# Routed tiles of two sizes, and a first stage with the variance by wide products

## What was changed

The routed stage still has 23 tiles, but 19 have 256 rows and the last 4 have 128. An expert whose rows leave an odd half tile puts it into one of the four small tiles, as long as there are any. The table of experts and rows is worked out in two parts: the 19 first, and the 4 after the splits of the first tile's weights. For a small tile, products of the first layer have 128 columns instead of 256, and the second layer, the transposes, the activations and the scatters do half.

In the first stage the variance comes from two products with a matrix of 1/256 into a whole 128x512 bank, so that every partition holds it; ScalarE takes the root, VectorE the reciprocal, on 128x512. The products that spread the scale over the partitions (`prep_scale`) go. Group 0 is brought to its first layer ahead of group 1, whose variance, root, normalization and router now lie between the first layer's first units.

```diff
-TILES = (TOKENS * CHOICES + EXPERTS2 * (TILE - 1)) // TILE
+SINGLES = 4
+HALF_TILES = (TOKENS * CHOICES + EXPERTS2 * (P - 1)) // P
+PAIRS = max((HALF_TILES - odd) // 2 + max(0, odd - SINGLES) for odd in range(EXPERTS2 + 1))
+TILES = PAIRS + SINGLES
...
+def subs_of(t):
+    return SUBS if t < PAIRS else 1
+
+
+def subs_through(t):
+    return sum(subs_of(i) for i in range(t % 2, t + 1, 2))
...
-        PREPARED_FROM = {2: 3, 3: 13}
+        PREPARED_FROM = {2: 4, 3: 13}
...
-            with sp.Fori(1, (TILES - PEELED) // XT) as i:
+            with sp.Fori(1, (TILES - PEELED) // XT - 1) as i:
                 for j in range(XT):
                     load_tile(XT * i + PEELED + j, (PEELED + j) % XT, 2 * i + (PEELED + j) // 2 - 1)
-
-            sp.wait_ge(added[0], 16 * SUBS * (TILES - TILES // 2))
-            sp.wait_ge(added[1], 16 * SUBS * (TILES // 2))
+            sp.wait_ge(experts_done, 2)
+            sp.wait_ge(tiles_done, 2)
+            for t in range(PAIRS, TILES):
+                load_tile(t, t % XT, t // 2 - 1, 1)
...
             def deviation(g):
-                act.wait_ge(inv_done, g + 1)
-                act.activation(rstd[:, g % 2, :], rstd[:, g % 2, :], ACT.Sqrt).then_inc(rstd_done, 1)
+                act.wait_ge(var_ready, g + 1)
+                act.activation(spread_of[g % 2], prep_banks(g)[0][:, :], ACT.Sqrt, bias=ln_eps).then_inc(root_done, 1)
...
+            act.wait_ge(eps_set, 1)
+            deviation(0)
             mask_part(2)
-            deviation(0)
+            split_hi(0, 0, 0)
+            normed(0)
+            split_hi(0, 0, 2)
+            split_hi(0, 0, 1)
             x_high(2)
             cond_w_high(2)
-            split_hi(0, 0, 0)
-            normed(0)
+            blocks_off(0)
             squares(1)
-            split_hi(0, 0, 2)
-            deviation(1)
-            blocks_off(0)
-            split_hi(0, 0, 1)
-            normed(1)
             split_hi(0, 0, 3)
...
-                    if t == 3:
+                    if t == 0:
+                        deviation(1)
+                    if t == 1:
+                        normed(1)
+                    if t == 4:
...
-            def inverse(g):
-                A = prep_banks(g)[0]
-                dve.wait_ge(var_ready, g + 1)
-                link(dve.tensor_scalar(rstd[:, g % 2, :], A[:, 0:GT], LN_EPS, None, ALU.add))
-                dve.reciprocal(rstd[:, g % 2, :], rstd[:, g % 2, :]).then_inc(inv_done, 1)
-
             def normed(g):
-                B = prep_banks(g)[1]
-                dve.wait_ge(rstd_ready, g + 1)
+                spread = spread_of[g % 2]
+                dve.wait_ge(root_done, g + 1)
+                dve.reciprocal(spread, spread).then_inc(inv_done, 1)
+                dve.wait_ge(inv_done, g + 1)
                 for c in range(DC):
-                    dve.tensor_tensor(Y[:, c, cols(g)], Y[:, c, cols(g)], B[:, :], ALU.mult).then_inc(normed_done, 1)
+                    dve.tensor_tensor(Y[:, c, cols(g)], Y[:, c, cols(g)], spread, ALU.mult).then_inc(normed_done, 1)
...
-            inverse(0)
-            x_low(2)
+            normed(0)
             conditioned(1)
-            normed(0)
+            normed_low(0)
+            split_lo(0, 0, 0)
+            dve.wait_ge(root_set, 2)
+            top_blocks(0)
             centred(1)
-            split_lo(0, 0, 0)
-            normed_low(0)
-            dve.wait_ge(root_set, 2)
-            inverse(1)
-            top_blocks(0)
-            cond_w_low(2)
             split_lo(0, 0, 2)
-            normed(1)
-            split_lo(0, 0, 1)
...
+                        x_low(2)
+                    if t == 1:
+                        normed(1)
+                    if t == 2:
+                        cond_w_low(2)
+                        split_lo(0, 0, 1)
+                    if t == 3:
                         top_blocks(1)
...
+            link(dve.tensor_scalar(r_half, r_end, -float(P), None, ALU.add))
+            link(dve.tensor_tensor(r_cmp, r_half.unsqueeze(2).to_broadcast([P, E8, 8]),
+                                   con[:, C_TILE_ROWS:C_TILE_ROWS + 8].unsqueeze(1).to_broadcast([P, E8, 8]), ALU.is_gt))
+            link(dve.tensor_reduce(r_full, r_cmp, AX_X, ALU.add))
+            link(dve.tensor_tensor(r_odd, r_tiles, r_full, ALU.subtract))
+            link(dve.tensor_tensor_scan(r_alone, ones_w[:, 0:E8], r_odd, 0.0, ALU.mult, ALU.add))
+            link(dve.scalar_tensor_tensor(r_alone, r_alone, float(SINGLES), r_odd, ALU.is_le, ALU.mult))
+            link(dve.tensor_tensor(r_tiles, r_tiles, r_alone, ALU.subtract))
+
+            def spread(count, first, n, base):
+
+                link(dve.tensor_tensor_scan(r_end, ones_w[:, 0:E8], count, 0.0, ALU.mult, ALU.add))
+                link(dve.tensor_tensor(r_begin, r_end, count, ALU.subtract))
+                past, own, rows_at = (a[:, first:first + n, :] for a in (r_past, r_own, r_from))
+                iota_t = con[:, C_IOTA:C_IOTA + n].unsqueeze(2).to_broadcast([P, n, E8])
+                dve.tensor_tensor(past, r_end.unsqueeze(1).to_broadcast([P, n, E8]), iota_t, ALU.is_le)
+                link(dve.tensor_tensor(own, r_begin.unsqueeze(1).to_broadcast([P, n, E8]), iota_t, ALU.is_le))
+                link(dve.tensor_reduce(r_te[:, first:first + n], past, AX_X, ALU.add))
+                link(dve.tensor_scalar(r_te[:, first:first + n], r_te[:, first:first + n], float(E8 - 1), None, ALU.min))
+                dve.tensor_copy(te_sb[:, first:first + n], r_te[:, first:first + n]).then_inc(experts_done, 1)
+                dve.tensor_tensor(own, own, past, ALU.subtract)
+                link(dve.scalar_tensor_tensor(r_begin, r_begin, -float(TILE), base, ALU.mult, ALU.add))
+                link(dve.tensor_tensor(rows_at, con[:, C_TILE_ROWS:C_TILE_ROWS + n].unsqueeze(2).to_broadcast([P, n, E8]),
+                                       r_begin.unsqueeze(1).to_broadcast([P, n, E8]), ALU.add))
+                link(dve.tensor_tensor(own, own, rows_at, ALU.mult))
+                link(dve.tensor_reduce(r_base[:, first:first + n], own, AX_X, ALU.add))
+                link(dve.scalar_tensor_tensor(r_base[:, first:first + n], past[:, :, E8 - 1], float(EXPERTS2 * TOKENS),
+                                              r_base[:, first:first + n], ALU.mult, ALU.add))
+                dve.tensor_copy(te_sb[:, TE + first:TE + first + n], r_base[:, first:first + n]).then_inc(tiles_done, 1)
+
+            spread(r_tiles, 0, PAIRS, con[:, C_PLACE:C_PLACE + E8])
             for q in range(QUARTERS):
                 split_lo(W_MO, 0, q)
-
-            def tokens_lo(t, slot):
+            link(dve.scalar_tensor_tensor(r_full, r_full, float(TILE), con[:, C_PLACE:C_PLACE + E8], ALU.mult, ALU.add))
+            spread(r_alone, PAIRS, SINGLES, r_full)
...
+            for t in range(PAIRS - 2, TILES):
+                pool.wait_ge(added[1 - t % 2], 16 * subs_through(t - 1))
+                if t + 2 < TILES:
+                    weigh_b2(t % 2, (t + 2) % XT, (t + 2) // XT + 1, t + 1, 1)
+                else:
+                    pool.wait_ge(moe_y_done, t + 1)
+                add_results(t % 2, t % XT, subs_of(t))
...
             def prep_var(g):
                 A = prep_banks(g)[0]
                 pe.wait_ge(sq_done, g + 1)
-                for i in range(GT):
-                    for c in range(DC):
-                        last = pe.matmul(A[:, i:i + 1], square[:, g % 2, c, i * P:(i + 1) * P], con[:, C_MEAN:C_MEAN + 1],
-                                         start=(c == 0), stop=(c == DC - 1))
+                for c in range(DC):
+                    last = pe.matmul(A[:, :], mean_w, square[:, g % 2, c, :], start=(c == 0), stop=(c == DC - 1))
                 last.then_inc(var_ready, 1)
-
-            def prep_scale(g):
-                B = prep_banks(g)[1]
-                pe.wait_ge(rstd_done, g + 1)
-                pe.wait_ge(dev_done, g + 1)
-                for i in range(GT):
-                    last = pe.matmul(B[:, i * P:(i + 1) * P], rstd[:, g % 2, i:i + 1].to_broadcast([P, P]), ident, start=True, stop=True)
-                last.then_inc(rstd_ready, 1)
 
             def prep_router(g):
...
             prep_var(0)
             prep_y(1)
-            prep_scale(0)
-            prep_mean(1)
             pe.wait_ge(vec_in, 16)
             prep_router(0)
-            prep_var(1)
+            prep_mean(1)
...
             l0_up(0, 0)
+            l0_up(0, 1)
             prep_off(0)
-            prep_scale(1)
-            l0_up(0, 1)
-            prep_router(1)
+            l0_up(0, 2)
             pe.wait_ge(block_w_done, 1)
             for g in range(GROUPS):
                 pe.wait_ge(block_x_done, g + 1)
                 for u in range(FC):
                     h = 2 * (g * FC + u)
-                    if g or u >= 2:
+                    if g or u >= 3:
                         l0_up(g, u)
                     l0_mask(g, u)
-                    if h == 6:
```

(111 more changed lines are left out.)

31 lines of the change are left out of this document (7 added, 24 removed).

## The program it belongs to

```python
def _L0_cond_ref(hidden, profile_ids, ...):
    z = relu(einsum('bsh,bhk->bsk', hidden, Wd) + bd)
    y = hidden + einsum('bsk,bkh->bsh', z, Wu) + bu
    mu = mean(y, axis=-1)
    var = mean(square(y - mu), axis=-1)
    return (y - mu) * rsqrt(var + EPS) * g + b

def _L0_ffn_ref(x, ...):      # 16 blocks of 64 hidden units, the top 4 by a router are kept
    ...

def _L1_ffn_ref(x, Wr, W1, b1, W2, b2):
    probs = softmax(einsum('bsh,eh->bse', x, Wr))
    top_v, top_i = top_k(probs, 2)
    top_v = top_v / sum(top_v, axis=-1)
    for e in range(8):
        w_e = sum(where(top_i == e, top_v, 0.0), axis=-1)
        h = gelu(einsum('bsh,mh->bsm', x, W1[e]) + b1[e])
        out = out + (einsum('bsm,hm->bsh', h, W2[e]) + b2[e]) * w_e
    return out

x = x + _L0_ffn_ref(_L0_cond_ref(x, ...), ...)
x = x + _L1_ffn_ref(_L1_cond_ref(x, ...), ...)
```

## Baseline

| | us |
|---|---|
| median of 3 runs | 967.88 (966.87 to 968.12) |
| the profiled execution | 966.21 |
| its span in the trace | 964.4 |
| TensorE busy, of the span | 913.5 (95%) |
| VectorE busy | 534.6 (55%) |
| ScalarE busy | 490.0 (51%) |
| GpSimd busy | 234.5 (24%) |

### Its profile

How to read it: one execution, slowest core, us unless ns; L and a number is a source line. 1 busy time by engine, 2 the same in 40 slices (tenths; PEclk the granted TensorE clock), 3 DMA queues, 4 the chain that set the end, 5 groups by cost and what they waited for, 6 DMA issues and landing times.

```text
span 964.4 us, 16076 instructions
## 1 busy us (share of the span) xinstructions
PE 913.5 (95%) x6037; PEld 829.5 (86%) x6037; DVE 534.6 (55%) x929; ACT 490.0 (51%) x797; POOL 234.5 (24%) x135
## 2 busy tenths in 40 slices
PE   6999998999999999999999999982999999999995
PEld 3778776888888888889999999981899999999995
DVE  4754446322232234225467667655677777777772
ACT  4533234322242223225455555532788888888882
POOL 2010003030010000001112333323144444444443
PEclk9799999899999999999999999995899999999998
DMA  7210003979223002004455655404788888888873
GB/s 252 63 54 1 1 1 125 267 177 268 63 88 130 0 1 88 0 0 137 151 165 182 197 176 183 135 34 158 230 231 234 235 229 233 232 230 230 232 177 33
DMA packets 55552, 135.60 MB, mean 141 GB/s; under 512 B 8680, under 2 KB 25832, under 8 KB 55502
## 3 DMA queue, kind: packets, MB, share of 16 engines
q1 hardware_dynamic: 43150, 107.48, 36.6%
q0 software_dynamic: 12352, 27.43, 12.8%
HBM read 105.10 MB, written 29.79 MB: 140 GB/s over the span
## 4 chain that ended last, share of the span: by engine, by line
PE 90%; DVE 4%; DMA 2%; ACT 2%; issue 1%; POOL 0%; POOLq 0%; SPq 0%; DVEq 0%; ACTq 0%
PE bank L1145 28%; PE bank L1147 27%; PE bank L1146 27%; PE bank L1509 1%; PE bank L1446 1%; PE bank L1184 1%; DMA routed_x<-rows,small 1%; PE bank L1274 1%; PE bank L1355 1%; DMA big<-routed_x 1%; PE bank L1192 1%; PE bank L1212 1%; PE bank L1427 1%; DVE big L862 0%; DMA big<-in_xT 0%
## 5 line engine op out<-in xcount | busy, mean ns | idle before, releaser
L1145 PE MATMUL bank<-act_hi,w_hi 128*128 128x256 f32 (+2 forms) x912 | 293.6, 322 | 3.2 <-DVE act_lo L983 1.4
L1147 PE MATMUL bank<-act_hi,w_lo 128*128 128x256 f32 (+2 forms) x912 | 287.2, 315 | 0.0
L1146 PE MATMUL bank<-act_lo,w_hi 128*128 128x256 f32 (+2 forms) x912 | 287.1, 315 | 0.0
L624 DVE SCALAR_TENSOR_TENSOR h_lo<-bank,h_hi 128x512 fp32r<-128x512 f32 x192 | 132.3, 691 | 275.5 <-ACT h_hi L368 275.4
L368 ACT ACTIVATE h_hi<-bank 128x512 fp32r<-128x512 f32 x192 | 114.5, 598 | 328.4 <-PE bank L1147 267.4
L1145 PEld LDWEIGHTS bank<-act_hi,w_hi 128*128 128x128 f32 x912 | 175.3, 192 | 15.9 <-DVE act_lo L983 1.8
L1146 PEld LDWEIGHTS bank<-act_lo,w_hi 128*128 128x128 f32 x912 | 175.6, 193 | 10.1
L1147 PEld LDWEIGHTS bank<-act_hi,w_lo 128*128 128x128 f32 x912 | 175.2, 192 | 10.5
L1145 PE MATMUL bank<-h_hi,w_hi 128*128 128x512 f32 (+1 forms) x512 | 179.3, 350 | 2.7 <-DVE h_lo L624 2.7
L1146 PE MATMUL bank<-h_lo,w_hi 128*128 128x512 f32 (+1 forms) x512 | 172.9, 338 | 0.0
L1147 PE MATMUL bank<-h_hi,w_lo 128*128 128x512 f32 (+1 forms) x512 | 172.8, 337 | 0.0
(11 more groups left out here) (161 smaller groups left out, 946.9 us busy)
## 6 DMA issues: line engine op xcount, KB each, us to landing
raw<-in_w_moe SPq DMA_DIRECT2D x92, 512.0 KB, 4.8
raw<-in_w_ex SPq DMA_DIRECT2D x64, 512.0 KB, 4.0
routed_x<-rows POOLq DMA_DIRECT2D x2, 8385.0 KB, 43.3
raw<-in_w_sh SPq DMA_DIRECT2D x12, 512.0 KB, 4.1
big<-routed_x SPq DMA_DIRECT2D x23, 258.0 KB, 3.9
big<-in_moe_b SPq DMA_DIRECT2D x23, 128.0 KB, 5.4
big<-in_cond_w SPq DMA_DIRECT2D x8, 260.0 KB, 4.0
big<-in_xT SPq DMA_DIRECT2D x4, 512.0 KB, 5.0
```

Source lines behind the costliest of these rows:

```text
L624: dve.scalar_tensor_tensor(h_lo[:, u % RING, :], bank[u % RING][:, :], 0.0, h_hi[:, u % RING, :].bitcast(F32), ALU.max, ALU.subtract).then ...
L1145: pe.matmul(out, a_hi, b_hi, start=start, stop=False, skip_group_check=True)
L1146: pe.matmul(out, a_hi, b_lo, start=False, stop=False, skip_group_check=True)
L1147: return pe.matmul(out, a_lo, b_hi, start=False, stop=stop, skip_group_check=True)
```

## On the chip

The kernel now needs 3.2% more time.

The changed kernel takes 997.48 us (median of 4 runs, 996.14 to 1003.18) against 967.55 us before: a ratio of 1.0325 (95% interval 1.0289 to 1.036), 30 us slower. The profiled execution took 996.99 us, with a span of 995.2 us; the mean granted clock of TensorE fell from 0.971 to 0.94.

A forecast was written before the change was run, and what follows sets the result against it. The prediction took TensorE to bound the routed stage, and the first stage once its layer has started. Its terms, -11.7 + 2.5 - 5.5 = -14.7 us, gave 953 us, range 944 to 962.

The forecast's parts named there:

- the first stage: First stage: scale products go, -3 us for groups 2 and 3, -2.5 us for groups 0 and 1; -5.5 us.
- the half tiles: Routed stage: three half tiles of 9.8 us behind arriving weights, the last 8.4 us; 9.8 us saved.
- the seam: Between the stages: more linked VectorE steps, 4.4 us, partly taken up by 1.9 us of idle time; +2.5 us.
- The scale products: First stage: these products go, priced at 1.3 to 1.5 us a group; -3 us for groups 2 and 3.
- The new order of groups 0 and 1: First stage: layer starts earlier, TensorE then waits for group 1's router much as before; -2.5 us for both groups.
- the scatter: End of the routed stage: one scatter of 1.9 us leaves the tail, counted within the -11.7 us.
- The price of 128-column products: Routed half tiles: 48 products of the first layer at 0.11 us each, within about 8.5 us of TensorE.
- The rival named in the prediction: Routed stage: half tiles stay paced by weights at 11.9 us, 5.4 us saved; part of the 971 us case, chance 0.05.
- The rival named for the first stage: First stage: the wait for group 1's router grows by 6 us; part of the 971 us case, chance 0.05.

## Looking back

### Why the prediction was wrong

Main cause: the reciprocal on 128x512. It takes 3.34 us on VectorE, four times, each time in the chain variance, root, reciprocal, normalization, router, and TensorE takes its instructions in order and has the router next. The first-stage change alone made the kernel 24.1 us slower (991.95 against 967.82 us); with the reciprocal replaced by a multiplication of the same tile, 0.41 us, it was 6.6 us slower. So 17.5 of the 24.1 us are the reciprocal's. That is more than 4 x (3.34 - 0.41) = 11.7 us. TensorE, once it had waited, went on at half clock: the 16 records of a router took 3.57 us behind a wait of 7.4 us, and 1.93 us behind one of 0.5 in the kernel before; between 20 and 170 us the mean granted clock was 0.87 with the reciprocal and 0.93 without it. How much of the remaining 5.8 us is the clock's was not measured by itself.

The second cause, of about the same size, is the tail. With the tokens of the last two tiles loaded earlier, and nothing else altered, the changed kernel took 978.2 instead of 997.5 us: the wait for these tokens and the half clock behind it cost 19.3 us. Between the forecast of 953 us and the result lie 44 us: the first stage missed by 29.6 us and the tail by 19.3, the half tiles and the seam were 1.5 us better than forecast, and some 3 us are not explained.

Point by point:

- **First stage, forecast -5.5 us, measured +24.1 us: the step that failed.** The forecast counted the products that go and said that TensorE would wait for group 1's router much as before. It had no term for the root and the reciprocal on 128x512 that come in their place. The kernel before did its reciprocal on 128x4, in 0.18 us by its trace, and that row says nothing of 128 times as many elements; on 128x512 it took 3.34 us. The wait for routers, 0.5 us before, became 17.2 us, and 6.7 us of it were left without the reciprocal.
- The scale products were priced at 1.3 to 1.5 us a group, from rows in which the clock was still coming back up (a mean granted clock of 0.68 around the second). In the trace before, at full clock, group 2's take 1.05 us. And removing them gained nothing in sum: with the old order and no reciprocal the kernel was still 1.9 us slower than before. There TensorE waited 3.15 us in front of group 1's mean, where scale products had been issued, and the mean took 3.78 us at half clock instead of 1.98. The scale products had filled a stretch in which TensorE would have waited.
- **The new order of groups 0 and 1** was taken to be worth a start of the layer some microseconds earlier. Against the kernel before, it costs 5.7 us with the reciprocal (24.1 against 18.4 us slower) and 4.7 us without (6.6 against 1.9). Group 1's variance and router now stand between the first units in TensorE's own order, and it has nothing to issue past them: without the reciprocal 4.5 us of waiting were left in front of group 1's router.
- **The seam between the stages, forecast +2.5 us: right.** From the last token's slots to the first routed product the changed kernel takes 2.7 us longer, and VectorE's idle time before the tokens is used up.
- **The half tiles, forecast 9.8 us for three, paced by arriving weights, and 8.4 for the last, -11.7 us with the scatter: the size came out, the reason for the three did not.** With the last two tiles' tokens loaded earlier the four steps took 9.9, 9.6, 8.0 and 7.9 us, and the routed change alone, with its seam, gained 10.7 us (957.1 against 967.8), where the forecast had 11.7 - 2.5 = 9.2. In that run TensorE waited for nothing in these steps and issued 88, 87 and 72 instructions in the first three: its own products set the pace, not the weights. That the first two steps came out near 9.8 us is luck. The price of 128-column products, 0.11 us, held in the half tiles. The Trainium skill ("TensorE: Matmul & The Clock Gate", section "Back-to-back issue gap") says that the spacing of a stream of weight loads and matmuls is set by both, and gives about 81 ns at 128 columns; the trace has 0.11 us for these float32r products, and the measurement decides.
- **The wait for the last tiles' tokens was missed.** A token buffer comes free when the scatter of the tile four earlier has landed, and the load also takes its turn in the queue behind two quarters of weights. In the kernel before, with steps of 11.9 us, the loads were held by a scatter once, for 0.6 us, and TensorE did not wait; with steps of 9.9 us TensorE waited 3.5 us for the last tile's tokens, whose load had been held by the scatter for 1.7 us. Loading the tokens earlier took away the hold and the place in the queue together, so their shares are not known. In that wait the granted clock fell from 1.00 to 0.50 and stayed there almost to the end, so the last two half tiles took 18.9 and 14.8 us. The rival named in the prediction, steps of 11.9 us paced by weights, was not what happened: TensorE waited only for tokens there.
- The rival named for the first stage, a wait at group 1's router that grows by 6 us, was the right place: that wait grew from 0.5 to 7.4 us, and those of all four groups came to 17.2 us.

In sum, with the routed change alone the median gained 2.7 us, with runs between 959 and 980 us, and the first-stage change alone lost 24.1 us. Together they lost 30: in the profiled execution of both, the clock fell in the wait for the last half tile and came back only for the last few products, and in that of the routed change alone it fell a half tile earlier and came back after some 17 us.

The Trainium skill ("VectorE: DVE Perf Modes", section "First, the fixed hardware budget") says that the reciprocal is an iterative divide with a repeat count of 8. If that makes it eight times the multiplication of 0.41 us, it would take an estimated 3.3 us; the trace has 3.34 us. That the count is the reason is not shown by one size: eight times the two-operand pass of 0.69 us would be 5.5 us.

### What to carry to other kernels

Price what a change adds, by its own operation at its own size, before counting what it removes: moving a reciprocal from 128x4 to 128x512 turned 0.18 us into 3.34 us on the chain that TensorE waits for. Where tiles get shorter, follow every buffer round its ring: a chain of scatter, reload and transpose that fits while every step takes 11.9 us need not fit once some take 9.9. A TensorE wait can cost several times its length through the clock (here a wait of 3.5 us and the half clock behind it cost 19.3 us), so a saving that opens a gap may lose, and removing products that fill a gap may gain nothing.

### What was not expected of the hardware

After a wait of 3.46 us the granted clock stayed at 0.50 (1.2 GHz) for 28.6 us, while TensorE issued half tiles without a gap (48 products of 128 and 24 of 256 columns in each); with the routed change alone, after a wait of 2.8 us, it came back to 1.00 (2.4 GHz) after some 17 us of the same work. In half tiles that met no wait it stayed at 1.00, and in the first full tile of the changed kernel (256 columns) the pace of the products doubled 4.2 us after the first one. What makes the difference is not shown.
